# Tree masks moved from TensorE to GpSimd, four norm sums kept in PSUM, small VectorE operations folded, and a new order

## The edit

Chunks 8 to 23 of each half (trees two and three) lose their mask matmul. Instead the one-hot leaf choice `selT` of trees two and three is written to DRAM, loaded back in four parts of 256 KB so that each leaf's row is repeated on 64 partitions, and GpSimd multiplies the relu's output by it in place (`tree_pick`); the leaf matmul waits for that. The loaded mask constants shrink accordingly, and the packs are loaded in another order. The sums before norms 1, 3, 4 and 5 are written back into PSUM and read there by the norm. Of each half, the index conversion (`moe_index_float`) and one operation of the step size (`ssm_base`) are folded into their neighbours. All engines' lists are reordered.

```diff
-            for p in ("heads", "mlp"):
+            load_pack("heads"); load_experts(0); load_pack("mlp"); load_experts(1); load_pack("scan")
+            sp.dma_start(bits[:], t["bits"][:, 0:BITS_USED]).then_inc(bits_in, 16)
             sp.dma_start(trees[:], t["trees"]).then_inc(tree_in, 16)
+            def repeat_leaves(h):
+                sp.dma_start(leaves_out[h].rearrange("two f c t -> c two f t"), selT[h][0:LEAVES, 1:3, :])._wait_ge(sel_T[h], 2).then_inc(leaves_stored[h], 16)
+                for f in (1, 2):
+                    for two in range(2):
+                        rows = leaves_out[h][two, f - 1].rearrange("c t -> (c t)").unsqueeze(0).to_broadcast([LW, CH * T])
+                        part = sp.dma_start(picked[h][two * LW:(two + 1) * LW, (f - 1) * CH * T:f * CH * T], rows)
+                        if f == 1 and two == 0:
+                            part._wait_ge(leaves_stored[h], 16)
+                        part.then_inc((picked_in, picked_last)[f - 1][h], 16)
+            repeat_leaves(0); repeat_leaves(1)
...
-                m = MM(P[h][k % 2][:, 0:T], fw1[:, f, c, :], xT[h][:], start=True, stop=False)
+                m = MM(P[h][k % 2][:, 0:T], fw1[:, f, c, :], xT[h][:], start=True, stop=f > 0)
...
+                if f > 0:
+                    m.then_inc(hid_ps[h], 1)
...
-                relus = (hid_act, hid_dve)[k % 2][h]
+                ready, count = ((hid_act, hid_dve)[k % 2][h], k // 2 + 1) if f == 0 else (hid_picked[h], k - CH + 1)
...
+            def summed(h, w):
+                return ln_r[h] if w in (0, 2) else P[h][{1: 1, 3: 0, 4: 0, 5: 2}[w]]
+
             def ln_stats(h, w):
                 for b in range(G):
-                    i = V.bn_stats(ln_st[h][:, b, :], cols(ln_r[h], b))
+                    i = V.bn_stats(ln_st[h][:, b, :], cols(summed(h, w), b))
...
-                    i = V.tensor_scalar(cols(dst, b), cols(ln_r[h], b), ln_mv[h][:, b, 0:1], ln_rs[h][:, b, :],
+                    i = V.tensor_scalar(cols(dst, b), cols(summed(h, w), b), ln_mv[h][:, b, 0:1], ln_rs[h][:, b, :],
...
-            def moe_index_float(h):
-                step(h, V.tensor_copy(topf[h][:, :, 0:2], topi[h][:, :, 0:2])._wait_ge(lg_read[h], 1))
...
-            def ssm_base(h):
-                step(h, V.tensor_scalar(dt[h], dt[h], DT_MAX - DT_MIN, DT_MIN, ALU.mult, ALU.add)._wait_ge(dve_step[h], steps[h]))
...
-                V.scalar_tensor_tensor(dt[h], za[h], DT_MAX - DT_MIN, dt[h], ALU.mult, ALU.add)._wait_ge(sp_log[h], 1).then_inc(dt_ready[h], 1)
+                V.scalar_tensor_tensor(dt[h], dt[h], DT_MIN / (DT_MAX - DT_MIN), za[h], ALU.add, ALU.add)._wait_ge(sp_log[h], 1).then_inc(dt_ready[h], 1)
...
+            def tree_pick(h, k):
+                f, c = divmod(k, CH)
+                if c == 0:
+                    pool.wait_ge((picked_in, picked_last)[f - 1][h], 32)
+                x = hid[h][k % 4]
+                Q.tensor_tensor(x, x, picked[h][:, (k - CH) * T:(k - CH + 1) * T], ALU.mult)._wait_ge((hid_act, hid_dve)[k % 2][h], k // 2 + 1).then_inc(hid_picked[h], 1)
...
+            ssm_hc(1, 4); ssm_hc(1, 5); ssm_hc(1, 6); tree_pick(0, 8); tree_pick(0, 9); tree_pick(0, 10)
+            att_res(1); tree_pick(0, 11); tree_pick(0, 12); tree_pick(0, 13); tree_pick(0, 14); tree_pick(0, 15)
...
+            tree_pick(0, 21); tree_pick(1, 8); tree_pick(1, 9); tree_pick(0, 22); tree_pick(1, 10)
...
+            tree_pick(1, 20); tree_pick(1, 21); tree_pick(1, 22); tree_pick(1, 23)
```

More of the change, by code:

```diff
@@ L47 @@
 PACK_OF = {name: pack for pack, fields in PACKS.items() for name, _ in fields}
-BITS = [("leafmask", NK * 128), ("leafmiss", 3 * 128)]
+BITS = [("leafmiss", 3 * 128), ("leafmask", NK * 128)]
+BITS_USED = (3 + CH) * 128
 def column_of(fields, name):
@@ L88, in decoder @@
         packs = {p: sb("pack_" + p, [128, sum(w for _, w in f)]) for p, f in PACKS.items()}
-        bits = sb("pack_bits", [128, sum(w for _, w in BITS)], U16)
+        bits = sb("pack_bits", [128, BITS_USED], U16)
         def const(name, rows=128):
@@ L155, in decoder @@
         h1T = halves("h1T", [128, 2, T])
-        top, topf = halves("top", [128, G, 8]), halves("topf", [128, G, 8])
+        top = halves("top", [128, G, 8])
         topi = halves("topi", [128, G, 8], U32)
@@ L172, in decoder @@
         amx, aden = halves("amx", [128, G]), halves("aden", [128, 2 * G])
+        picked = [p.bitcast(BF16) for p in pt_room]
+        leaves_out = [nc.dram_tensor(f"leaves_out{h}", (2, 2, CH, T), BF16).ap() for h in range(HALVES)]
         node_bits, selT = halves("node_bits", [128, T], BF16), halves("selT", [128, 3, T], BF16)
@@ L207, in decoder @@
         hid_ps, hid_act, hid_dve, hid_used = sems("hid_ps"), sems("hid_act"), sems("hid_dve"), sems("hid_used")
-        tree_qk = sems("tree_qk")
+        tree_qk, hid_picked, leaves_stored = sems("tree_qk"), sems("hid_picked"), sems("leaves_stored")
+        picked_in, picked_last = sems("picked_in"), sems("picked_last")
         PS_QKV, PS_VK, PS_QT, PS_MIX, PS_OUT = 0, G + 1, G + 2, G + 3, G + 4
@@ L235, in _, with load_pack, load_experts @@
             sp.dma_start(ctxT[:], t["ctxT"]).then_inc(ctx_in, 16)
-            for p in ("heads", "mlp"):
+            def load_pack(p):
                 sp.dma_start(packs[p][:], t[p]).then_inc(pack_in[p], 16)
-            for i in range(2):
+            def load_experts(i):
                 es = slice(i * E // 2, (i + 1) * E // 2)
                 sp.dma_start(experts[:, :, es, :], t["experts"][:, :, es, :]).then_inc(expert_in[i], 16)
-            sp.dma_start(packs["scan"][:], t["scan"]).then_inc(pack_in["scan"], 16)
-            sp.dma_start(bits[:], t["bits"]).then_inc(bits_in, 16)
+            load_pack("heads"); load_experts(0); load_pack("mlp"); load_experts(1); load_pack("scan")
+            sp.dma_start(bits[:], t["bits"][:, 0:BITS_USED]).then_inc(bits_in, 16)
             sp.dma_start(trees[:], t["trees"]).then_inc(tree_in, 16)
+            def repeat_leaves(h):
[8 more added lines that the diff above has]
+            repeat_leaves(0); repeat_leaves(1)
             for h in range(HALVES):
@@ L548, in tree_leaves @@
                         MM(bank[:, 0:T], cols(b2parts, f), selT[h][:, f, :], start=True, stop=False)._wait_ge(sel_T[h], f + 1)
-                    m = MM(bank[:, 0:T], fw2[:, f, c, :], x, start=False, stop=(c == CH - 1))._wait_ge(relus, k // 2 + 1)
+                    m = MM(bank[:, 0:T], fw2[:, f, c, :], x, start=False, stop=(c == CH - 1))._wait_ge(ready, count)
                 else:
@@ L558, in tree_leaves @@
                         if b == 0:
-                            m._wait_ge(relus, k // 2 + 1)
+                            m._wait_ge(ready, count)
                 m.then_inc(hid_used[h], 1)
@@ L569, in _ @@
[L569 to L588, removed]
@@ L614, in _ @@
-            tree_leaves(0, 23); tree_leaves(1, 19); tree_leaves(1, 20); tree_hidden(1, 22); tree_hidden(1, 23)
-            tree_mask(1, 22); tree_mask(1, 23); att_turn(1, 1); tree_leaves(1, 21); tree_leaves(1, 22)
-            tree_leaves(1, 23); att_out(0, 1); att_out(1, 1)
+            ctx_ak(0); attn0_out(0); attn0_kv(1); ctx_av(0); attn0_mix(1); ctx_hk(1); ctx_hv(1); attn0_out(1)
+            ctx_ak(1); ctx_mk(0); turn(0, 1); ctx_av(1); ctx_mk(1); heads_q(0); fold_expert(0, 0)
+            fold_expert(0, 1); scores(0, 0); scores(0, 1); fold_expert(0, 2); scores(0, 2); scores_turn(0, 0)
@@ new lines, in _ @@
+            scores(0, 3); scores_turn(0, 1); fold_expert(0, 3); scores_turn(0, 2); turn(1, 1); scores(0, 4)
+            scores_turn(0, 3); scores(0, 5); values(0, 0); heads_q(1); scores(0, 6); scores_turn(0, 4)
+            scores(0, 7); scores_turn(0, 5); fold_expert(1, 0); scores_turn(0, 6); fold_expert(1, 1)
+            scores_turn(0, 7); scores(1, 0); values(0, 1); scores(1, 1); scores_turn(1, 0); fold_expert(1, 2)
+            mlp_in(0); scores(1, 2); mlp_out(0); scores_turn(1, 1); scores(1, 3); fold_expert(1, 3); fold_scan()
@@ new lines, in _ @@
+            scores(1, 4); fold_step(); turn(0, 2); scores(1, 5); moe_logits(0); moe_experts(0, 0)
+            moe_experts(0, 1); scores_turn(1, 2); moe_experts(0, 2); scores_turn(1, 3); moe_experts(0, 3)
+            scores_turn(1, 4); values(1, 0); scores(1, 6); scores_turn(1, 5); scores(1, 7); turn(0, 3)
+            fill(0, 1, 0); scores_turn(1, 6); ssm_in(0); scores_turn(1, 7); ssm_rates(0, 0); ssm_inp(0)
+            ssm_rates(0, 1); values(1, 1); ssm_rates(0, 2); ssm_rates(0, 3); mlp_in(1); ssm_rates(0, 4); mlp_out(1)
@@ new lines, in _ @@
+            ssm_rates(0, 5); ssm_rates(0, 6); ssm_gather(0, 0); ssm_rates(0, 7); turn(1, 2); fill(1, 1, 128)
+            moe_logits(1); moe_experts(1, 0); moe_experts(1, 1); fill(0, 0, 0); fill(0, 0, 0); fill(0, 0, 0)
+            ssm_gather(0, 1); moe_experts(1, 2); moe_experts(1, 3); ssm_turn(0); fill(0, 1, 0); fill(0, 1, 0)
```

(83 more changed lines are left out.)

97 lines of the change are left out of this document (11 added, 86 removed).

## The computation

```python
x = _layernorm(x + L0_attn(x));  x = _layernorm(x + L0_xattn(x, ctx))
x = _layernorm(x + L0_ffn(x))                    # 8 experts, top 2
x = _layernorm(x + L1_attn(x))                   # state-space scan
x = _layernorm(x + L1_xattn(x, ctx))
x = _layernorm(x + L1_ffn(x))                    # three trees

def _fff(x, node_w, node_b, w1, b1, w2, b2):     # 15 nodes, 16 leaves, 64 hidden per leaf
    for _ in range(4):
        score = einsum('nd,nd->n', xf, node_w[cur]) + node_b[cur]
        cur = 2 * cur + 1 + (score >= 0)
    sel = one_hot(cur - 15, 16)
    hidden = relu(einsum('nd,ldh->lnh', xf, w1) + b1[:, None, :]) * sel.T[:, :, None]
    return einsum('lnh,lho->no', hidden, w2) + sel @ b2

def _L1_ffn(x, ...):
    q, k, v = _fff(x, q...), _fff(x, k...), _fff(x, v...)
    return softmax(q @ k.T / sqrt(128)) @ v

# the scan's step size
dt = softplus(...) * (DT_MAX - DT_MIN) + DT_MIN;  dA = dt * A;  barA = exp(dA)
inp_term = einsum('bdn,bn,bd->bn', dA, b, u)
```

## The kernel as it stood

| | |
|---|---|
| time, median of 3 (lowest to highest) | 171.29 us (171.06 to 171.39) |
| the profiled execution, its own time | 171.27 us |
| its span on the slowest core (all cores) | 169.6 us (167.3 to 169.6) |
| TensorE matmul busy | 154.6 us, 91% |
| VectorE busy | 107.7 us, 64% |
| ScalarE busy | 65.6 us, 39% |
| GpSimd busy | 32.1 us, 19% |
| chain that ended last, by engine | TensorE 65%, VectorE 23%, issue 4%, ScalarE 2%, DMA 2% |

### Its profile

The page is one execution under the profiler, slowest core; times in us unless marked ns, Lnnn a source line. Parts: engine busy times, 40 slices in busy tenths (PEclk is TensorE's granted clock), DMA queues, the critical chain, the costliest instruction groups (busy, mean ns, idle before and its releaser), DMA issues.

```text
span 169.6 us, 3036 instructions; the slowest of 8 cores (167.3 to 169.6 us)
## 1 busy us (share of the span) xinstructions
PE 154.6 (91%) x1104; PEld 117.7 (69%) x1104; DVE 107.7 (64%) x279; ACT 65.6 (39%) x167; POOL 32.1 (19%) x42
## 2 busy tenths in 40 slices
PE   0798979999999998999799999999999999999970
PEld 0647966765795665887546788686878878888960
DVE  0069667788678998389999589696354231223263
ACT  3002632444325284755311574632343522314212
POOL 7200751000004000038620105860100000000000
PEclk9999999999999999999999999999999999999997
DMA  3999999970000000000000000000000000000002
GB/s 71 224 305 338 334 321 350 351 282 2 0 4 0 0 0 4 0 4 2 0 0 0 0 4 0 0 0 0 4 2 0 0 4 2 0 0 0 4 0 62
DMA packets 3054, 11.33 MB, mean 67 GB/s; under 512 B 256, under 2 KB 1792, under 8 KB 2400
## 3 DMA queue, kind: packets, MB, share of 16 engines
q1 hardware_dynamic: 3040, 11.14, 20.6%
HBM read 10.88 MB, written 0.26 MB: 66 GB/s over the span
## 4 chain that ended last, share of the span: by engine, by line
PE 65%; DVE 23%; issue 4%; ACT 2%; DMA 2%; DVEq 0%; SPq 0%
PE bank L531 12%; PE bank L549 8%; PE bank L341 7%; PE bank L447 5%; DVE ln_r L805 5%; DVE experts L839 5%; PE bank L557 4%; PE bank L367 3%; PE bank L354 3%; PE bank L395 3%; PE bank L538 3%; DMA pack_attn_in<-in_attn_in 2%; DVE ln_st L659 2%; DVE x L678 2%; PE bank L274 1%
## 5 line engine op out<-in xcount | busy, mean ns | idle before, releaser
L531 PE MATMUL bank<-xT,trees 128*128 128x256 f32 x96 | 27.2, 380 | 0.0
L878 DVE TENSOR_SCALAR experts<-bank,pack_scan 128x256 f32<-128x256 f32 x24 | 11.2, 478 | 22.6 <-PE bank L538 20.9
L1152 POOL TENSOR_TENSOR experts<-experts,pt 128x512 f32<-128x512 f32 x14 | 17.6, 1271 | 33.2 <-DVE experts L839 33.0
L1068 ACT ACTIVATE experts<-bank,pack_scan 128x256 f32<-128x256 f32 x24 | 11.2, 473 | 24.6 <-PE bank L538 24.6
L839 DVE TENSOR_TENSOR_SCAN experts<-experts,bank 128x512 f32<-128x512 f32 x16 | 18.7, 1204 | 1.5 <-PE bank L468 0.9
L531 PEld LDWEIGHTS bank<-xT,trees 128*128 128x128 f32 x96 | 16.3, 191 | 3.0
L549 PE MATMUL bank<-experts,trees 128*128 128x256 f32 x64 | 17.6, 381 | 0.0
L341 PE MATMUL bank<-kblk,qrow 128*128 128x512 f32 x32 | 16.2, 600 | 0.9 <-DVE qrow L733 0.9
L447 PE MATMUL bank<-pt,adecs 128*128 128x256 f32 x64 | 15.8, 384 | 0.2 <-DVE pt L822 0.2
L981 ACT ACTIVATE pt<-bank 128x512 f32<-128x512 f32 x16 | 9.5, 595 | 13.3 <-PE bank L354 11.1
L739 DVE TENSOR_REDUCE mx<-bank 128x4 f32<-128x512 f32 x16 | 11.0, 688 | 3.9 <-PE bank L341 3.8
(11 more groups left out here) (178 smaller groups left out, 263.9 us busy)
## 6 DMA issues: line engine op xcount, KB each, us to landing
experts<-in_experts SPq DMA_DIRECT2D x2, 2048.0 KB, 18.3
trees<-in_trees SPq DMA_DIRECT2D x1, 3072.0 KB, 30.4
pack_bits<-in_bits SPq DMA_DIRECT2D x1, 864.0 KB, 22.7
pack_heads<-in_heads SPq DMA_DIRECT2D x1, 643.5 KB, 7.4
pack_mlp<-in_mlp SPq DMA_DIRECT2D x1, 521.0 KB, 8.4
pack_scan<-in_scan SPq DMA_DIRECT2D x1, 333.5 KB, 21.0
xin<-in_x SPq DMA_DIRECT2D x2, 128.0 KB, 3.6
out<-xo SPq DMA_DIRECT2D x2, 128.0 KB, 1.8
```

The lines of the kernel that those rows point to most:

```text
L531: m = MM(P[h][k % 2][:, 0:T], fw1[:, f, c, :], xT[h][:], start=True, stop=False)
L878: V.tensor_scalar(hid[h][k % 4], P[h][k % 2][:, 0:T], fb1[:, k:k + 1], 0.0, ALU.add, ALU.max)._wait_ge(hid_ps[h], k + 1).then_inc(hid_dve[ ...
L1068: A(hid[h][k % 4], P[h][k % 2][:, 0:T], ACT.Relu, bias=fb1[:, k:k + 1])._wait_ge(hid_ps[h], k + 1).then_inc(hid_act[h], 1)
L1152: Q.tensor_tensor(by_seq(hs[h][u % STATES], T), by_seq(hs[h][u % STATES], T), bc[h][:, T:2 * T].unsqueeze(1).to_broadcast([128, 2, T]), AL ...
```

## On the chip

The kernel after takes 165.5 us (median; undisturbed runs 165.08 to 165.54), the kernel before 171.3 us.

A forecast was written before the change was run, and what follows sets the result against it. The prediction took TensorE to bound the trees and VectorE the stretch from 80 to 90 us. It summed 171.3 - 3.5 - 0.6 + 0.8 to a stated 167.4, plus 0.4: 167.8 us, range 166.0 to 170.6.

The forecast's parts named there:

- Masks, 32 x 0.11 us = 3.5 us: In the trees, where TensorE is saturated, taking out 32 mask matmuls at 0.11 us each saves 3.5 us.
- GpSimd about level with TensorE, 0.8 us charged: Late in the trees, GpSimd's multiplications take some 15 us against TensorE's 14 us; the last adds latency; 0.8 us lost.
- 0.4 us added for the new order: In the VectorE-bound middle, the new order of the lists may cost time; 0.4 us added.
- Sums in PSUM, counted as nothing: At the norms, keeping the sums in PSUM neither saves nor costs time; 0 us.
- Folded operations, 0.6 us: Between 80 and 90 us, two VectorE operations fewer per half; about 0.6 of 1.2 us lies on the path and is saved.
- GpSimd as the slowest link, or a late reload: In the trees, multiplications over 1 us plus a late reload give back 5 us or more, about 173 us; slower 0.15.

## Afterwards

### Why the prediction was wrong

**The main cause.** The kernel became 5.9 us faster, and two things make it. First, TensorE sets the pace in the trees, and 32 mask matmuls left it: the stage from the first node matmul to the last output matmul fell from 60.4 to 56.9 us, and putting the masks alone back raised it to 60.2 us and the time to 169.2 us. Second, the new order leaves TensorE other work while a chunk takes its detour over GpSimd, and it orders the work ahead of the trees better: all other parts of the change in the old order took 169.1 us, the new order without them 170.1 us, both together 165.5 us. By the ratios to before, the parts are worth 2.7 us (0.9843) and the order 1.4 us (0.9919), so 1.8 us exist only where both meet (the intervals leave 0.5 and 0.4 us either way on the first two). The traces repeat better: from the first matmul of the first attention's key-value product to the last instruction the cores of a kernel mostly agree within 0.1 us. By them the parts are worth 2.1 us, the order 1.15 us, and both together 2.6 us more than that, of which 2.0 lie in the trees.

**Masks, 32 x 0.11 us = 3.5 us: right.** It was priced by the distance from a mask matmul to the next one, not by its recorded 0.27 us, which would have given 8.7 us. With the masks put back, these distances add up to 3.5 us and the tree stage is 3.3 us longer on every core.

**GpSimd about level with TensorE, 0.8 us charged: wrong in size.** The prediction expected GpSimd's multiplications to take about as long as TensorE's work in the second half of the trees, and a last one to add latency. One took 0.67 us, nearly the 0.73 us it was priced at, 32 of them 21.0 us, and GpSimd was busy for 7.1 and 7.2 us in two stretches of 10 us in the trees. Their cost on the path is 0.2 us (3.3 us between the tree stages with and without the masks, against 3.5). The fear was not empty: with the old lists the tree stage was 59.1 us, 2.2 us longer, and for half of that TensorE stood waiting for multiplications. With the same multiplications on GpSimd, the lists made this difference.

**0.4 us added for the new order: the wrong sign.** This step failed most. A reordering was taken as a risk for the stretch in which VectorE looked full, though the longer chain of a chunk demanded one. Alone the order saves 1.15 to 1.4 us; with the other parts in place 3.2 us by the ratios and 3.8 us by the traces.

**Sums in PSUM, counted as nothing: wrong.** With the four sums put back in SBUF the kernel took 166.3 us, 0.8 us more (1.1 us by the ratios): 1.0 us more ahead of the trees and 0.25 us in them. In the kernel before, a normalization that takes 0.34 us took 1.29 us, held while GpSimd worked from 80.81 to 82.09 us, in the very stretch (80 to 90 us) that the prediction had marked as full of VectorE's work. The prediction read the busy time of that stretch as work, and 0.95 us of it was a wait inside an instruction.

**Folded operations, 0.6 us: too much.** Unfolded, the kernel took 166.0 us, 0.5 us more, with overlapping intervals; by the traces the stretch ahead of the trees grew by 0.23 us and nothing else changed. The prediction put an operation of 128x256 and a small one of each half between 80 and 90 us. Of the four only half 1's index conversion lies there (0.17 us, at 86.75 us in the kernel before); half 0's lies at 56.87 us, and the two of the step size, 0.29 us each, lie at 69.34 and 98.54 us, the first of them ahead of a wait of 0.23 us for ScalarE. All four take 0.9 us, not 1.2.

**The sum itself was wrong.** 171.3 - 3.5 - 0.6 + 0.8 is 168.0, not 167.4, and with 0.4 more it is 168.4. The terms as given thus forecast a gain of 2.9 us, half of the measured one; the slip moved the stated time towards the truth by accident. With the terms as the traces give them (ahead of the trees sums 1.04, folds 0.23 and order 0.81 us, together 2.08 against 2.07 measured; 3.44 us in the trees; 0.39 us behind them, which no term foresaw and whose cause stays open) the sum is 165.4 us.

**GpSimd as the slowest link, or a late reload: no cost, but the reload was near.** This was the prediction's way to a slower kernel. The multiplications took 0.67 us, not over 1 us. The prediction gave the storing and reloading of the leaf choice about 7 us to hide in. The first two parts for the second half of the sequences landed 7.9 us after the store was issued, just as the relu was ready on the slowest core, and on two other cores the first multiplication waited 0.7 and 0.25 us for them. The tree stage is 56.9 us on these cores too, because the leaf matmul behind that multiplication came later still.

### What to carry to other kernels

Price an instruction on a saturated TensorE by the distance to the start of the next, and expect that price back if the detour's latency is hidden: a new hop between engines needs a new list, and the list can be worth more than the hop (here 3.2 to 3.8 us, against 0.67 us for each hop). In a stretch where VectorE looks full, compare the longest with the median duration of each operation: 1.29 against 0.34 us is a hold, and moving a source to PSUM ended it for 0.06 us an operation; a hold ahead of something that TensorE needs can also be put behind it. Interacting parts should be judged together: of 5.9 us, 1.8 to 2.6 belonged to neither the parts nor the order alone. And compare kernels by stretches that begin behind the loads: here they repeat within 0.1 us, while their starts differ by up to 2.7 us between the cores of one kernel.

### What was not expected of the hardware

In the kernel with the old order and GpSimd's first steps in the new one, TensorE idled 3.3 us for VectorE, and on its slowest core the granted clock then fell. The busy time of that core in four stretches, the clock behind GpSimd's entry:

```profile
20.00:25.00 5.00, 3.98 (x31) 3.55 (x29) 1.66 (x7) 1.23 (x5) 3.18 (x3) 1.00 0.97 324
25.00:30.00 5.00, 2.76 (x4) 1.22 (x5) 2.76 (x6) 1.68 (x5) 0.00 (x0) 0.79 1.13 363
30.00:35.00 5.00, 5.00 (x27) 3.70 (x26) 3.20 (x6) 0.87 (x2) 0.00 (x0) 0.87 0.93 336
35.00:40.00 5.00, 5.00 (x29) 3.27 (x27) 3.52 (x8) 3.73 (x9) 0.00 (x0) 1.00 0.09 39
```

A mean of 0.79 is a mix of the two levels, 2.4 and 1.2 GHz. Three cores of the same execution (mean clock 0.999) kept 1.00 in these stretches, and needed 92.2 us from the first key-value product to the first node matmul; the five others (0.980 to 0.988) needed 93.6 to 93.9 us. The first score matmul came 13.8 us after that product on all eight, but the waits ahead of it differed: the five whose clock fell stood idle for 3.3 us in one piece, the three others for 2.5 to 2.6 us, and for 0.4 to 0.5 us before that, for the experts' weights. The kernel that differs from this one only by the place of GpSimd's first steps needed 89.6 us. So the wait of some 3 us cost every core 2.6 us and five of them another 1.4 to 1.7 us, and the slowest core sets the time: 174.4 against 169.1 us. That the clock makes the difference between the cores was read from the trace, not tested by itself.

The kernel after has a hold of its own: two small operations of VectorE (128x128 and 128x1, at 51.7 us) took 0.54 and 0.41 us beside short GpSimd instructions, against 0.22 and 0.15 us in the kernel before, where they ran ahead of these. What it costs was not measured.
